# Halves of ctx merged by ScalarE and VectorE from step 5 on, and ctx score rows picked by a matmul with a four-column constant

**Trace summary.** The page is one execution under the profiler, slowest core; times in us unless marked ns, Lnnn a source line. Parts: engine busy times, 40 slices in busy tenths (PEclk is TensorE's granted clock), DMA queues, the critical chain, the costliest instruction groups (busy, mean ns, idle before and its releaser), DMA issues.

```text
span 627.1 us, 14261 instructions
## 1 busy us (share of the span) xinstructions
PE 552.2 (88%) x3703; PEld 287.5 (46%) x3758; DVE 478.9 (76%) x1473; ACT 344.4 (55%) x671; POOL 415.9 (66%) x404
## 2 busy tenths in 40 slices
PE   4602565999999999999999999999999999999993
PEld 2301232545454555454545554555555455555551
DVE  2367983887888888888878787888887978786661
ACT  1168562555555555555465565555555666666640
POOL 2363655767777777777777777777777777757331
PEclk9955577999999999999999999999999999999997
DMA  8999994788979798979797879886827364533110
GB/s 310 426 345 356 397 360 142 201 299 212 324 201 327 204 306 223 326 212 316 205 324 204 314 208 305 233 274 196 269 68 185 92 189 160 170 119 119 65 78 2
DMA packets 63721, 145.27 MB, mean 232 GB/s; under 512 B 32796, under 2 KB 33180, under 8 KB 55968
## 3 DMA queue, kind: packets, MB, share of 16 engines
q0 software_dynamic: 25776, 67.54, 34.1%
q10 hardware_dynamic: 12672, 58.72, 28.4%
q1 hardware_dynamic: 25200, 18.11, 9.4%
HBM read 112.42 MB, written 35.83 MB: 236 GB/s over the span
## 4 chain that ended last, share of the span: by engine, by line
PE 74%; DMA 9%; issue 4%; POOL 4%; DVE 3%; SPq 2%; ACT 2%; ACTq 1%; POOLq 0%
PE ps_mm L762 52%; PE ps_lnT L741 9%; DMA w_all<-in_w_T 5%; PE ps_e L638 4%; PE ps_x L670 3%; DMA xb<-in_x,meta 3%; PE ps_bcast L733 2%; POOL queue L462 2%; DVE w_all L878 2%; PE ps_rows L724 1%; ACT w_all L533 1%; SPq L416 1%; DMA queue<-payload,entry 1%; POOL out L481 1%; POOL xb L475 1%
## 5 line engine op out<-in xcount | busy, mean ns | idle before, releaser
L762 PE MATMUL ps_mm<-w_all,hiT 128*128 x1080 | 323.5, 382 | 0.5
L762 PE MATMUL ps_mm<-w_all,loT 128*128 x540 | 205.4, 380 | 0.0
L475 POOL DMA_INDIRECT xb<-in_x,meta x136 | 149.3, 1098 | 68.6 <-issue 31.5
L584 ACT ACTIVATE hiT<-ps_lnT 128x512 f16<-128x512 f32 x135 | 80.6, 597 | 183.7 <-PE ps_lnT L741 183.1
L481 POOL DMA_INDIRECT out<-res,meta x135 | 135.9, 1007 | 63.9 <-issue 35.7
L462 POOL DMA_INDIRECT queue<-payload,entry x128 | 126.9, 992 | 70.3 <-DVE payload L1003 35.6
L1123 DVE SCALAR_TENSOR_TENSOR res<-ps_mm,pick_scale,xb 128x512 f32<-128x512 f32 x135 | 101.3, 751 | 81.7 <-PE ps_mm L762 79.8
L762 PEld LDWEIGHTS ps_mm<-w_all,hiT 128*128 128x128 f16 x1080 | 99.7, 98 | 126.5 <-issue 25.6
L554 ACT ACTIVATE junk<-xb,meta 128x512 bf16<-128x512 f32 x136 | 97.0, 713 | 29.0 <-DMA xb<-in_x,meta 25.1
L576 ACT ACTIVATE ln<-xb,ln_bias,rstd 128x512 f32<-128x512 f32 x135 | 108.4, 803 | 0.0
L1109 DVE SCALAR_TENSOR_TENSOR xb<-xb,delta,ps_bcast 128x512 f32<-128x512 f32 x136 | 100.6, 739 | 9.7 <-PE ps_bcast L733 8.6
(11 more groups left out here) (122 smaller groups left out, 411.7 us busy)
## 6 DMA issues: line engine op xcount, KB each, us to landing
c_in<-in_ctxT ACTq DMA_DIRECT2D x22, 1024.0 KB, 7.3
x_in<-in_xT ACTq DMA_DIRECT2D x22, 1024.0 KB
w_all<-in_w_T SPq DMA_DIRECT2D x8, 1024.0 KB, 30.1
c_in<-in_ctxT_blocks ACTq DMA_DIRECT2D x6, 1024.0 KB, 10.6
x_in<-in_xT_blocks ACTq DMA_DIRECT2D x6, 1024.0 KB
c_in<-in_ctxT SPq DMA_DIRECT2D x3, 1024.0 KB, 5.4
x_in<-in_xT SPq DMA_DIRECT2D x3, 1024.0 KB
meta<-queue SPq DMA_DIRECT2D x136, 3.0 KB
```

Source lines behind the costliest of these rows:

```text
L475: pool.indirect_dma_start(xb[:, n % X_BUFS, :], None, x_rows, bass.IndirectOffsetOnAxis(ap=meta[:, n, 0:1].bitcast(U32), axis=0), bounds_c ...
L584: nc.scalar.activation(hiT[:, n % 2, :], ps_lnT[:, :], ACT.Copy).then_inc(hi_set, 1)
L762: last = nc.tensor.matmul(ps_mm[:, n % 2, :], lhs[:, n % 2, xs], w[:, bass.ds(e, 1), here].rearrange("p a h -> p (a h)"), start=(k == 0), ...
```

**Starting point.**

| what | value |
|---|---|
| median of 3 runs | 634.73 us |
| profiled execution: own time, span | 628.93 us, 627.1 us |
| busy over the span: PE, DVE, ACT, POOL | 88%, 76%, 55%, 66% |
| busy from 200 to 300 us: PE, DVE, ACT, POOL | 98.96, 83.27, 56.96, 75.75 us |
| the same stretch: granted TensorE clock, DMA share | 1.00, 0.85 |
| records of expert matmuls of `hiT` and `loT` there | 300, for 25 tiles of 12 |
| chain that ended last: PE share | 74% |
| ctx scoring (L638), 200 to 300 us | 8.18 us busy |

**Task.**

```python
def xattn(decoder, encoder, w, bias):            # w: 1024 values
    w_enc, w_dec = w[:512], w[512:]
    return (decoder @ w_dec)[:, :, None] + (encoder @ w_enc)[:, None, :] + bias

def ffn(x, gate_w, expert_w):                    # 8 experts, one chosen per token
    chosen = argmax(einsum('bsh,eh->bse', x, gate_w), -1)
    return x + expert_w[chosen] applied to x

x = x + xattn(layernorm(x), ctx, w, bias)        # x, ctx: 32 x 512 x 512 f32
x = x + ffn(layernorm(x), gate_w, expert_w)
```

**Modification.** From step 5 on, ACT scales the first chunk of each ctx half by its weights in place, and DVE adds the second chunk times its weights. TensorE then sums over the partitions of this one merged chunk, with a matrix of ones. In all steps, two matmuls with `se` as the stationary matrix and a constant of four columns stand where two transposes of `se` stood. The merge of a half goes into slots 4 and 6 of a group of eight on DVE, the scaling into slots 3 and 5 on ACT.

```diff
+MERGED_FROM = 5
+SCALED_AT, MERGED_AT = (-5, -3), (-4, -2)
+        "first_rows": (p == ROWS * np.arange(P // ROWS)),
+        def merge_at(u, offset):
+            s, left = divmod(u - offset, TS)
+            return s if left == 0 and MERGED_FROM <= s < NS else None
 # ScalarE
+            def scale_ctx(s, h):
+                k, turn = input_buffer(2 * s + h)
+                act.wait_ge(c_loaded[k], 16 * turn)
+                nc.scalar.activation(c_in[:, k, 0, :], c_in[:, k, 0, :], ACT.Copy, scale=encw[:, 2 * h, 0:1])\
+                  .then_inc(c_scaled, 1)
 # TensorE
+            def score_merged(s, h):
+                if h == 0:
+                    pe.wait_ge(se_copied, s)
+                    pe.wait_ge(enc, at(ENC, s - 1, "now"))
+                k, turn = input_buffer(2 * s + h)
+                pe.wait_ge(c_merged, 2 * (s - MERGED_FROM) + h + 1)
+                for j in range(4):
+                    last = nc.tensor.matmul(ps_e[ROWS * j:ROWS * (j + 1), 0:BLOCK], ones[:, 0:ROWS],
+                                            c_in[:, k, 0, BLOCK * j:BLOCK * (j + 1)], start=(h == 0), stop=(h == 1))
+                last.then_inc(c_scored, 2)
             def transpose_enc(s):
-                    last = nc.tensor.transpose(ps_eT[:, h * P:(h + 1) * P], se[:, h * P:(h + 1) * P], ident)
+                    last = nc.tensor.matmul(ps_eT[:, 4 * h:4 * h + 4], se[:, h * P:(h + 1) * P], table("first_rows"),
+                                            start=True, stop=True)
                 for c in range(HC):
                     s = step_at(u, c)
-                    if s is not None:
+                    if s is not None and s >= MERGED_FROM:
+                        if c % 2 == 1:
+                            score_merged(s, c // 2)
+                    elif s is not None:
                         score_ctx(s, c)
 # VectorE
-                   ps_eT.rearrange("p (f b j r) -> p b j f r", f=2, b=2, j=2)[:, :, :, :, 0],
+                   ps_eT[:, 0:2 * HC].rearrange("p (f b j) -> p b j f", f=2, b=2),
+            def merge_ctx(s, h):
+                k, turn = input_buffer(2 * s + h)
+                dve.wait_ge(c_scaled, 2 * (s - MERGED_FROM) + h + 1)
+                stt(c_in[:, k, 0, :], c_in[:, k, 1, :], encw[:, 2 * h + 1, 0:1], c_in[:, k, 0, :],
+                    ALU.mult, ALU.add).then_inc(c_merged, 1)
```

More of the change, by code:

```diff
@@ L267, in build @@
         w_lo_set = sem("w_lo_set")
+        c_scaled = sem("c_scaled")
+        c_merged = sem("c_merged")
         c_scored = sem("c_scored")
@@ L606, in slot @@
                     load_x(m)
+                for h in range(2):
+                    s = merge_at(u, SCALED_AT[h])
+                    if s is not None:
+                        scale_ctx(s, h)
                 s = step_at(u, 3)
@@ L1151, in small @@
                         work(k)
+                for h in range(2):
+                    s = merge_at(u, MERGED_AT[h])
+                    if s is not None:
+                        merge_ctx(s, h)
                 for e in due(u, PLUS_AT):
```

**Forecast.** The prediction took TensorE to bound the steady stretch: 634.73 us - 12.5 us of scoring matmuls saved + 5.5 us of waits for VectorE = 627.7 us, between 620.5 and 636.0, with chance 0.67 for faster.

**Outcome.** New time over old: 1.0155, so slower.

| | before | with the change |
|---|---|---|
| median | 634.42 us (4 runs, 633.91 to 636.05) | 644.22 us (4 runs, 640.63 to 648.69) |
| ratio to before | 1 | 1.0155, 95% interval 1.0112 to 1.0198 |
| profiled execution: time, span | 628.93, 627.1 us | 644.86, 643.1 us |
| busy over the span: PE, DVE, ACT, POOL | 552.2, 478.9, 344.4, 415.9 us | 548.9, 501.1, 364.9, 431.7 us |
| length of a step of eight tiles | 32.17 us | 33.26 us |

The kernel became 1.55% slower, about 10 us. The length of a step is worked out from the starts of the `res` instructions in the timeline: tile 8 at 137.9 us and tile 96 at 491.7 us before, 138.7 and 504.7 us after, over 11 steps. Between these two executions, 16.0 us apart in their spans, 12 us lie in these 11 steps, in which 20 of the 22 merges run.

What follows compares the result with a forecast made beforehand.

Steps and rivals of the forecast that it cites:

- TensorE sets the pace, so that what it no longer issues comes off the end, as long as no other engine takes the lead: Steady stretch, 200 to 300 us: TensorE busy 98.96 of 100 us, so the 12.5 us it no longer issues shortens the kernel.
- The work taken off TensorE: Ctx scoring in 11 of 16 steps: four groups of eight matmuls become two, 2 x 0.57 x 11 = 12.5 us.
- VectorE's lateness makes TensorE wait 0.5 us a step, 5.5 us in all: First merge's slot: 0.42 us idle, VectorE about 0.9 us late, partly won back; TensorE waits 5.5 us in all.
- ScalarE has room for the scalings: 22 added scalings on ScalarE, estimated 1.4 us each over 1,024 values a partition, fit in its room.
- The swap of the two transposes costs nothing: Swap of the two small transposes on TensorE, counted as nothing in the forecast sum.
- The way to the other side: TensorE waits for `loT` in every slot: 22 merges x 0.9 us less 12.5 us, 7.3 us more, 642 us; slower had 0.17.

**Why the prediction was wrong.**

The prediction was 627.7 us, faster, and the kernel became 1.55% slower. The main cause of the outcome is that each merge on VectorE reads two operands from SBUF and thereby blocks the indirect DMA that GpSimd issues in that moment. With the merges replaced by reductions of nearly the same length that read one operand (1.21 us each and not 1.28) the kernel took 0.9979 of the time before (its ctx scores leave out the first chunks and the weights; the number of tiles stays), and with the merges 1.0155 and 1.0169 in two measurements, each beside the kernel before on the same chip: 1.0155 / 0.9979 is 1.0176, 11 us of 634. In the trace of the changed kernel the 22 DMAs that start within a merge take 1.27 to 1.91 us, and the 20 that were under way when one began 0.97 to 1.04 us. In the kernel before, none of 134 DMAs that start within a `scalar_tensor_tensor` with one operand in SBUF and one in PSUM takes longer than 1.05 us. GpSimd had almost nothing to spare, so the gathers came later, TensorE's waits for the normalised tiles grew from 8.6 to 27.9 us, and after such waits its granted clock fell to 0.50 three times in the trace; how much of the 11 us passes through the clock is open.

The Trainium skill, "SBUF — State Buffer", section "Who interferes with whom", has a rule for this: "A DVE instruction with two SBUF inputs contends with a GpSimd instruction that reads SBUF", and one with at most one SBUF input, outside the 2-port modes, does not. The indirect DMAs read their offsets from SBUF (`meta` or `entry`). If they count as such instructions, both kinds are as the rule says: 22 of 22 merges lengthen a DMA's issue, and none of the 22 reductions does. The same section of the Trainium skill says that `tensor_reduce` never contends on trn2, and the 37 DMAs beside a reduction, at most 1.04 us long, agree. That section of the Trainium skill also says that in a probe `tensor_tensor` did not stall DMAs, and infers that descriptor generation needs the write interface. For the indirect DMAs here the measurement differs: of 15 that start within a `tensor_tensor` of two SBUF operands in the kernel before, 14 take 1.12 to 1.49 us and not about 1.0.

- **TensorE sets the pace, so that what it no longer issues comes off the end, as long as no other engine takes the lead**: this is the step that failed first. The work taken off TensorE was sized well (22 groups fewer, and every group that is left still takes 0.57 us, so 12.5 us), but with the scalings and merges left out the kernel was only 0.22% faster than before. Against the kernel with the swap of the transposes alone (1.0034), the saving is worth 3.5 us of 12.5 by the ratios, 4.8 us by the medians. The prediction looked at ScalarE and VectorE for the engine that might take the lead, and not at GpSimd. GpSimd, which the page of the profile shows at 66% over the span and 76% in the steady part, was nearly full as well: 212 us of busy time and 210 gaps of 0.31 us fill 277 of 280 us in the kernel before. The rest of the saving became idle time: with the scalings and merges left out ScalarE's waits for gathered tiles rose from 25.1 us to 44.5 us, and TensorE's for the normalised tiles behind them from 8.6 to 16.5 us.
- **VectorE's lateness makes TensorE wait 0.5 us a step, 5.5 us in all**: wrong in kind. The merge was sized well (1.3 us predicted, 1.28 measured), but VectorE's time is not what cost. The run with reductions, 1.21 us each in the same slots, is as fast as the one with no merges (0.9979 and 0.9978). In place of the 5.5 us for lateness stands a term that the prediction did not have: about 11 us for the DMAs that the merges block.
- **ScalarE has room for the scalings**: held. The 22 scalings of 1.14 us are in the run with reductions too, and show nowhere.
- **The swap of the two transposes costs nothing**: missed by 2 us. The kernel with this swap alone took 1.0034 (1.0015 to 1.0054) of the time before. The trace shows 64 matmuls in place of 32, each with its load of `se` of 225 ns.
- **The way to the other side**, that each merge makes `loT` 0.9 us late and TensorE waits for it, gave 642 us. That is near the measured 644, but by luck: in the changed kernel TensorE has 0.0 us of idle time before the products of `loT`, and what it waited for were tiles whose gathers came late.

With the terms as the runs size them the sum is 634.4 - 3.5 (saving) + 2.1 (swap) + 11 (blocked DMAs) = 644 us. That this meets the measured time is no check, since the last term is taken from the ratio above. The trace has a count that stands near it: the 22 blocked DMAs take 35.4 us in all, 13 us more than 22 of the usual 1.01 us.

The trace of the kernel before already had the sign. Here are VectorE's long instructions of two SBUF operands, the splits of the weights, and the gathers beside them (timelines of DVE and of POOL before):

```profile
58.75 9.29 DVE L878 SCALAR_TENSOR_TENSOR w_all<-w_all,w_scale 128x2048 f16<-128x2048 f32 x4
68.30 2.35 DVE L878 SCALAR_TENSOR_TENSOR w_all<-w_all,w_scale 128x2048 f16<-128x2048 f32 x1
```

```profile
58.17 1.01 POOL L475 DMA_INDIRECT xb<-in_x,meta  x1 [0.31 <-issue]
59.48 2.49 POOL L475 DMA_INDIRECT xb<-in_x,meta  x1 [0.30 <-issue]
62.27 1.96 POOL L475 DMA_INDIRECT xb<-in_x,meta  x1 [0.30 <-issue]
64.54 2.12 POOL L475 DMA_INDIRECT xb<-in_x,meta  x1 [0.30 <-issue]
66.96 1.96 POOL L475 DMA_INDIRECT xb<-in_x,meta  x1 [0.30 <-issue]
```

The same instruction of GpSimd takes 1.01 us ahead of them and 1.96 to 2.49 us beside them.

What stays open is which part of GpSimd's chain holds back the saving on TensorE: its full row of issues, or the 13.45 us row of queue writes between a step's entries and the gather behind them. With every second store moved from GpSimd to another queue GpSimd had idle time, and the saving was still worth only 3.3 us by the medians (4.6 by the ratios); but that move itself made the kernel 0.8% slower, so it does not settle the question.

**What to carry to other kernels.**

Count an engine that issues DMAs by the spacing of its starts and not by its busy share: here 1.01 us of busy and 0.31 us of gap, 24 times in a step of 32.2 us, is a nearly full engine at "76%". Before work is moved from TensorE to VectorE, look at what VectorE's new instruction reads: in this kernel one with two SBUF operands held back an indirect DMA issued during it until 0.84 to 0.92 us after its end, and each of the 22 cost about half a microsecond. To see what an engine's saving is worth, run it with the costs left out; here that single run showed 0.2% where 2% was hoped for.

**What the runs showed of the hardware.**

- An indirect DMA of GpSimd that starts during a VectorE `scalar_tensor_tensor` of two f32 SBUF operands (128 x 1,024) ended 0.84 to 0.92 us after it, in all 44 cases of two traces, whether it had started 0.21 or 0.85 us into it. It is blocked, not slowed: the 38 that were under way when the merge began kept their 0.97 to 1.04 us.
- Beside a `tensor_reduce` of the same size and one operand the indirect DMAs kept their 0.97 to 1.04 us, and so did, at 1.05 us at most, 134 that started within a `scalar_tensor_tensor` with one operand in SBUF and one in PSUM.
- In the two traces of the changed kernel the granted clock fell to 0.50 seven times in the steady part, for 3.41 us each, each time after TensorE had been idle for 2.0 to 3.8 us; after 2.31 us of idle time at 154 us it did not fall. With reductions in place of the merges it fell once there, and in the kernel before never.
- A product of f32 with a 128 x 128 stationary matrix and four moving columns shows two loads of 225 ns on average and two matmuls. The next product starts 0.42 us after the start of two of them, where it started 0.23 us after the start of two transposes of 128 columns.
